# Score operands prepared two slots ahead, and value matmuls in two bursts in place of four

### What does this kernel compute?

```python
x = x + attn_a(layernorm(x))        # q, k, v, causal softmax, output projection
x = x + ffn(layernorm(x))           # mixes each row with the previous one, then:
                                    # sigmoid(xr @ Wr.T) * (relu(xk @ Wk.T) ** 2 @ Wv.T)
x = x + attn_b(layernorm(x))        # as attn_a, with rope on q and k
x = x + ffn(layernorm(x))
```

### What was edited?

Unit u+2 rather than u+1 is normalised, projected and rotated in body u, and its first term cast begins there; the rest of the split is finished in slot 0 of the next body. `xn_t` and the terms in DRAM get two buffers. The weights are read in place, without copies to `w_qkv` and `w_o`. The value matmuls of key tiles 0 and 1 follow each other at step 4, those of 2 and 3 at step 9.

```diff
-PV_AT = {2: 0, 5: 1, 8: 2, 10: 3}
+PV_AT = {4: (0, 1), 9: (2, 3)}
 ROUNDS = [
-    [(1, "xn_t", 1, 0), (2, "attn_t", -2, 0), (4, "max_t", -1, 3), (5, "oproj", -2, 0), (8, "qproj", 1, 0),
-     (10, "kproj", 1, 0)],
+    [(2, "attn_t", -2, 0), (4, "max_t", -1, 3), (5, "oproj", -2, 0)],
     [(3, "fx_t", -2, 0), (5, "max_t", 0, 0), (8, "fk", -2, 0), (10, "fr", -2, 0)],
-    [(4, "max_t", 0, 1), (7, "fv", -2, 0)],
+    [(1, "xn_t", 2, 0), (4, "max_t", 0, 1), (7, "fv", -2, 0), (8, "qproj", 2, 0), (10, "kproj", 2, 0)],
     [(1, "onat", -1, 0), (3, "max_t", 0, 2), (5, "onat", -1, 1), (7, "onat", -1, 2), (9, "onat", -1, 3),
      (11, "vproj", 1, 0)],
 ]
...
-        xn_t = sb("xn_t", [P, SEQ])
+        xn_t = [sb(f"xn_t{i}", [P, SEQ]) for i in range(2)]
-        terms_d = nc.dram_tensor("terms", (2, len(Q_TERMS), P, SEQ), BF16).ap()
+        terms_d = nc.dram_tensor("terms", (2, 2, len(Q_TERMS), P, SEQ), BF16).ap()
...
+        def weight(v, k):
+            at = (layer_of(v) * 4 + k) * DM
+            return w_all[:, at:at + DM]
...
 # SyncE, send_terms
-                    sp.wait_ge(aug_in[g], due(sp, v * 32))
+                    sp.wait_ge(aug_in[g], due(sp, (v - 1) * 32))
 # SyncE, body
                 fetch_terms(u, 1)
                 put_max(u - 1, 3)
-                swap(u + 1)
+                send_terms(u + 1)
                 fetch_terms(u, 2)
                 put_max(u, 0)
-                load_wo(u - 1)
                 fetch_terms(u, 3)
                 put_max(u, 1)
-                send_terms(u + 1)
+                swap(u + 2)
+                fetch_terms(u + 1, 0)
                 put_max(u, 2)
-                fetch_terms(u + 1, 0)
-                load_w(u + 2)
 # TensorE, body
                         if i in PV_AT:
-                            times_v(*pv_group(u, s), PV_AT[i])
+                            for kt in PV_AT[i]:
+                                times_v(*pv_group(u, s), kt)
 # ScalarE, body
-                        if (s, i) in ((1, 11), (2, 1)):
-                            cast_part(u + 1, 0, s - 1)
-                        if s == 2 and i in (5, 7):
+                        if (s, i) == (3, 11):
+                            cast_part(u + 2, 0, 0)
+                        if (s, i) == (0, 1):
+                            cast_part(u + 1, 0, 1)
+                        if s == 0 and i in (5, 7):
                             cast_part(u + 1, 1, i // 2 - 2)
-                        if s == 3 and 4 <= i < 4 + TILES and active(u + 2):
+                        if s == 1 and 4 <= i < 4 + TILES and active(u + 2):
 # VectorE, body
-                        if s == 1 and i in (0, 1):
-                            rotate_cos(u + 1, i)
+                        if s == 3 and i in (0, 1):
+                            rotate_cos(u + 2, i)
-                        if s == 2 and 2 <= i < 2 + TILES:
-                            first_stats(u + 2, i - 2)
-                        if s == 2 and i == 6:
+                        if s == 0 and 1 <= i < 1 + TILES:
+                            first_stats(u + 2, i - 1)
+                        if s == 0 and i == 5:
                             mean_var(u + 2, 0)
 # GpSimd, body: rest(u + 1) from slot 2 to slot 0, rotate from (u + 1, slot 1)
 # to (u + 2, slot 3), inv_std(u + 2, 0) from slot 3 to slot 1
...
```

More of the change, by code:

```diff
@@ L108, in build @@
         w_all = sb("w_all", [P, LAYERS * 4 * DM])
-        w_qkv = sb("w_qkv", [P, 3 * DM])
-        w_o = sb("w_o", [P, DM])
         w_ffn = sb("w_ffn", [P, 3 * DM])
@@ L171, in build @@
         x_ready = sem("x_ready")
-        w_in, wo_in, swap_in = sem("w_in"), sem("wo_in"), sem("swap_in")
+        swap_in = sem("swap_in")
         aug_in = [sem(f"aug_in{g}") for g in range(GROUPS)]
@@ L245, in _ @@
             load_x(1, x_in[1])
-            sp.wait_ge(w_all_in, 16)
             sp.wait_ge(setup, SETUP)
[L249 to L262, removed]
             def swap(v):
@@ L287, in send_terms @@
                         else parts[:, part:part + n, side, :]
-                    sp.dma_start(terms_d[side, t0:t0 + n].rearrange("t p n -> p t n"), src).then_inc(terms_out, 16)
+                    sp.dma_start(terms_d[v % 2, side, t0:t0 + n].rearrange("t p n -> p t n"), src).then_inc(terms_out, 16)
             def fetch_terms(v, g):
@@ L295, in fetch_terms @@
                 sp.wait_ge(p2_full, due(sp, (v - 1) * (P2_UNITS * GROUPS) + P2_UNITS * (g + 1)))
-                src = terms_d.rearrange("s t (d par pair) n -> par (t d) s pair n", par=2, d=DH)
+                src = terms_d[v % 2].rearrange("s t (d par pair) n -> par (t d) s pair n", par=2, d=DH)
                 for par in range(2):
@@ L343, in _ @@
             pe.wait_ge(const_in, 32)
+            pe.wait_ge(w_all_in, 16)
             def pass1(u, g, i):
@@ L414, in shared_round @@
                         pe.wait_ge(taken["xn_t"], due(pe, v + 1))
-                        pe.wait_ge(w_in, due(pe, (v + 1) * 16))
                     w = 0 if name == "qproj" else 1
@@ L418, in shared_round @@
                         pe.wait_ge(before[0], due(pe, before[1]))
-                    last = pe.matmul(shared[:, :], w_qkv[:, tile_t(w)], xn_t[:, :], start=True, stop=True)
+                    last = pe.matmul(shared[:, :], weight(v, w), xn_t[v % 2][:, :], start=True, stop=True)
                 elif name == "vproj":
@@ L423, in shared_round @@
                     for t in range(TILES):
-                        last = pe.matmul(shared[:, tile_t(t)], xn_t[:, tile_t(t)], w_qkv[:, tile_t(2)], start=True, stop=True)
+                        last = pe.matmul(shared[:, tile_t(t)], xn_t[v % 2][:, tile_t(t)], weight(v, 2), start=True, stop=True)
                 elif name == "max_t":
@@ L445, in shared_round @@
                     pe.wait_ge(taken["attn_t"], due(pe, v + 1))
-                    pe.wait_ge(wo_in, due(pe, (v + 1) * 16))
                     if before:
@@ L449, in shared_round @@
                     for t in range(TILES):
-                        last = pe.matmul(shared[:, tile_t(t)], attn_t[:, tile_t(t)], w_o[:, :], start=True, stop=True)
+                        last = pe.matmul(shared[:, tile_t(t)], attn_t[:, tile_t(t)], weight(v, 3), start=True, stop=True)
                 elif name == "fx_t":
@@ L524, in take @@
                 if name == "xn_t":
-                    act.wait_ge(made["vproj"], due(act, v))
+                    act.wait_ge(made["vproj"], due(act, v - 1))
                     act.wait_ge(made["xn_t"], due(act, v + 1))
-                    act.copy(xn_t[:, :], shared[:, :]).then_inc(taken[name], 1)
+                    act.copy(xn_t[v % 2][:, :], shared[:, :]).then_inc(taken[name], 1)
                 elif name in ("qproj", "kproj"):
@@ L877, in body @@
                                 inv_std(u - 2, 1)
[L878 to L885, removed]
                             if i in (1, 3):
@@ L889, in body @@
                                 rest(u + 1, 1, i // 2 - 3)
+                        if s == 1:
+                            if i == 1:
+                                inv_std(u + 2, 0)
+                        if s == 2:
+                            if i == 1:
+                                square(u - 2)
                         if s == 3:
@@ L892, in body @@
                                 add_ffn(u - 2)
-                            if i == 1:
-                                inv_std(u + 2, 0)
+                            if i == 3:
+                                rotate(u + 2, 1)
+                            if i == 6:
+                                rotate(u + 2, 2)
             run(pool, body)
```

### What did one profiled run look like?

One profiled execution on the slowest core, in us unless ns is written; L12 is line 12 of the kernel. 1 busy time (PEld: TensorE's weight loads), 2 busy tenths in 40 slices (PEclk: granted clock), 3 DMA queues, 4 the chain that ended last, 5 costly groups with the idle time before them and its releaser, 6 DMA issues.

```text
span 812.1 us, 17592 instructions
## 1 busy us (share of the span) xinstructions
PE 686.1 (84%) x5568; PEld 303.7 (37%) x5568; DVE 553.5 (68%) x2510; ACT 556.6 (69%) x1217; POOL 464.6 (57%) x842
## 2 busy tenths in 40 slices
PE   2288889989898989989898989899898989899854
PEld 0123234434344334434444434334344444333233
DVE  3476877877775777867777777778777777758020
ACT  2227777877786877868787877778787878667511
POOL 2345655748483765738484766748484847535211
PEclk9999989999998999999999999999999999989785
DMA  6424242333223241332224242423323342300200
GB/s 200 126 65 130 70 128 49 113 85 102 78 64 109 69 128 48 113 81 68 91 71 129 70 128 54 135 58 103 88 70 92 70 128 70 119 26 22 82 13 14
DMA packets 58108, 70.29 MB, mean 87 GB/s; under 512 B 5792, under 2 KB 43552, under 8 KB 57888
## 3 DMA queue, kind: packets, MB, share of 16 engines
q1 hardware_dynamic: 58016, 69.16, 29.8%
HBM read 29.03 MB, written 27.26 MB: 69 GB/s over the span
## 4 chain that ended last, share of the span: by engine, by line
PE 42%; POOL 16%; DMA 12%; SPq 10%; ACT 10%; issue 6%; DVE 3%; POOLq 0%; ACTq 0%; DVEq 0%
PE pv L391 11%; DMA aug<-terms 8%; PE p L359 6%; SPq L288 6%; PE shared L419 5%; PE shared L463 4%; POOL qk_rest L847 4%; POOL parts L849 4%; PE p L375 4%; SPq L310 4%; PE shared L471 3%; DMA terms<-parts 3%; POOL probs L800 3%; ACT probs L510 3%; ACT xn L571 2%
## 5 line engine op out<-in xcount | busy, mean ns | idle before, releaser
L640 DVE CUSTOM_DVE_ANT_0 spill<-p,causal 128x128 bf16<-128x128 f32 (+3 forms) x1024 | 448.3, 485 | 161.5 <-PE p L359 159.3
L510 ACT ACTIVATE probs<-p 128x512 f32<-128x512 f32 (+2 forms) x768 | 369.2, 530 | 69.9 <-PE p L375 69.3
L800 POOL TENSOR_SCALAR_AFFINE_SELECT probs<-probs 128x512 f32<-128x512 f32 x256 | 161.6, 637 | 239.1 <-ACT probs L510 209.1
L359 PE MATMUL p<-aug 48*128 48x256 bf16 (+3 forms) x1024 | 236.1, 314 | 60.4 <-DMA aug<-terms 41.4
L375 PE MATMUL p<-aug 51*128 51x512 bf16 (+3 forms) x1024 | 226.3, 311 | 15.1 <-ACT probs L510 9.6
L391 PE MATMUL pv<-probs,v_aug 128*32 128x512 f32 (+3 forms) x2048 | 199.9, 464 | 1.0 <-ACT o_t L518 1.0
L359 PEld LDWEIGHTS p<-aug 48*128 48x128 bf16 x1024 | 70.9, 96 | 236.7 <-DVE rmax L640 121.4
L640 DVE DVE_READ_ACCUMULATOR2_ANT rmax<- 128x1 f32 x1024 | 84.7, 83 | 0.1
L375 PEld LDWEIGHTS p<-aug 51*128 51x128 bf16 x1024 | 67.9, 95 | 42.3 <-ACT probs L510 30.4
L391 PEld LDWEIGHTS pv<-probs,v_aug 128*32 128x32 f32 x2048 | 41.0, 109 | 60.2 <-issue 55.4
L438 PE MATMUL shared<-ident,o_t 128*128 128x128 f32 x256 | 42.1, 287 | 6.5 <-DVE attn L683 5.8
(11 more groups left out here) (70 smaller groups left out, 764.5 us busy)
## 6 DMA issues: line engine op xcount, KB each, us to landing
aug<-terms SPq DMA_DIRECT2D x128, 192.0 KB, 3.7
terms<-parts SPq DMA_DIRECT2D x32, 384.0 KB, 3.1
terms<-parts SPq DMA_DIRECT2D x32, 256.0 KB, 3.2
qk_sw<-qk SPq DMA_DIRECT2D x30, 256.0 KB, 3.6
terms<-parts SPq DMA_DIRECT2D x32, 128.0 KB, 3.1
aug<-nmax_t SPq DMA_DIRECT2D x256, 3.0 KB
w_qkv<-w_all SPq DMA_DIRECT2D x16, 192.0 KB, 2.2
x_sb<-in_x SPq DMA_DIRECT2D x8, 256.0 KB, 5.7
```

Source lines behind the costliest of these rows:

```text
L359: last = pe.matmul(out[:, n_, :], aug[row:row + TERM_ROWS, 0, pair, qt * P:(qt + 1) * P], aug[row:row + TERM_ROWS, 1, pair, 0:length], sta ...
L510: act.activation(dst, src, ACT.Exp).then_inc(exp_done, 1)
L640: last = dve.tensor_tensor_reduce(out=spill[:, g % 2, GH * P * (qt * (qt + 1) // 2) + j * length:GH * P * (qt * (qt + 1) // 2) + (j + 1) * ...
L800: pool.affine_select(out=blk, in_=blk, compare_op=ALU.is_ge, fill=0.0, base=0, pattern=[[0, GH], [1, P]], channel_multiplier=-1).then_inc( ...
```

### How fast was the old version?

| | |
|---|---|
| median of 3 runs | 813.87 us (809.06 to 814.45) |
| profiled execution | 814.23 us |
| its span | 812.1 us |
| TensorE busy | 686.1 us (84%) |
| ScalarE busy | 556.6 us (69%) |
| VectorE busy | 553.5 us (68%) |
| GpSimd busy | 464.6 us (57%) |
| chain that ended last | TensorE 42%, GpSimd 16%, DMA 12%, SyncE's queue 10%, ScalarE 10% |

### Faster or slower?

The kernel now needs 10.4% more time.

The changed kernel takes 895.41 us (median of 4 runs, 894.28 to 896.63). Beside it the kernel before took 811.46 us (4 runs). The ratio is 1.1042, with a 95% interval of 1.0975 to 1.1109: 84 us slower. Times are medians of runs in the fast state; a run of one experiment (888.52 us, changed kernel with bursts at 2 and 10) and one of the kernel before beside it (824.61 us) fell in a slow state and are left out.

What follows compares the result with a forecast made beforehand. It took TensorE to set the time, held up by the loop through the fetch into aug. Sum: 813.9 - 26 - 6 + 15 + 4 = 801 us, range 785 to 819.

Steps and rivals of the forecast that it cites:

- Fewer bursts save 6 us: Value matmuls, two bursts fewer per slot: 0.2 us saved per slot, only where TensorE bounds; about 0.4 a unit, 6 us.
- The loop through the fetch is taken off the path, worth 26 us: Chain through GpSimd differences, term stores and fetch into aug: TensorE's 1.74 us wait per unit goes, 26 us over 15 units.
- 15 us are given back as q waits for the gate: Slot 2: after fv, q's projection waits for VectorE's gate (0.7 us), row maximum ahead; 1 us a unit, 15 us lost.
- five queued waits: Part of the old loop between the six stores of the terms and the 3.63 us fetch into aug.
- The durations of before hold after: Unspoken, whole sum: gains and costs were priced with times from the old kernel's profile; no size given.
- VectorE's fuller slots cost 4 us: Slots 0 and 3: statistics, aggregates and rotations bunch on VectorE, about 10 us each slot; 0.3 us a unit, 4 us lost.
- at the worst the maxima starve and it ends at 830: Row maxima starve, TensorE's idle before them grows 2.5 us a unit, ending at 830 us; slower by over 1% given 0.14.

### Why was the prediction wrong?

It gave 801 us, 785 to 819, and a faster kernel as likeliest; it came to 895.41.

- **The main cause of the outcome is the two value bursts at steps 4 and 9 in place of four.** The bursts alone, put into the old kernel, cost 54.5 us (871.12 against 816.60); the changed kernel with its four bursts put back took 843.15 us instead of 895.41. At 4 and 9 the bursts leave steps 10, 11 and 0 to 3 without value matmuls. There TensorE has only short matmuls behind VectorE's row maxima and ScalarE's exponentials and normalised rows; it waits, and its granted clock falls to half. In the old kernel the place is the larger part of this: bursts of the same length at steps 2 and 10 cost 17.1 us (829.25 against 812.18), so that 37.4 of the 54.5 are the place. In the changed kernel the same move brought some 25 us (870.54).
- **"Fewer bursts save 6 us."** This step failed. The fixed part of a burst was rightly read: pairs take 1.64 and 0.79 us at full clock where the four took 1.00, 0.78, 0.57 and 0.42, so 0.34 us less per slot. But the prediction put the bursts down as work with a price, and the place in the sequence as free. The old bursts at 10 and 2 were also what TensorE did while VectorE caught up. Even in units whose clock never fell, two bursts took 48.59 us and four 46.12.
- **"The loop through the fetch is taken off the path, worth 26 us; 15 us are given back as q waits for the gate."** The first half came true: the wait for the fetch, 22.6 us between 100 and 700 us, became nothing in the changed kernel, and the stretch from the projection of v to the attention's transposes fell from 5.23 to 1.89 us a unit. (What the prediction calls five queued waits are four copies of row maxima and the fetch's own issue on SyncE's queue; no term hangs on it.) The second half failed: it counted 1 us for the wait behind the gate and nothing for the projections of q and k themselves. In slot 0 these had been free. From the output projection to the next transposes of normalised rows the old kernel takes 9.50 us with them, the changed one 9.75 without, and 9.75 with six matmuls put there whose results nobody reads. In slot 2 they are on TensorE's path: from the matmuls of fv to the next transposes of the attention output it took 4.41 us before and 7.75 after, 3.34 us more, as much as the other stretch gained (and that stretch lost a group of transposes to slot 2 as well). The wait for the gate is in it (16.2 us between 100 and 700 us, about 1.4 a unit). With q and k ahead of the gate and four bursts the kernel took 846.13 us, no less than 843.15 without that move, but at a clock that falls in every unit of both; at full clock the gate's price was not measured.
- **The earlier preparation alone was a loss.** With four bursts kept it took 843.15 us, 26.5 over the old kernel, and the clock falls once in a unit, in the stretch that the projections had left. When unread matmuls of the same 2.2 us held the clock at 1.00, it took 825.16 us, 12.2 over the old kernel of those runs; the stretch after fv is 7.25 us there.
- **"The durations of before hold after."** This assumption was not spoken out, and it carried the whole sum. In the steady part of the old kernel the mean granted clock is 0.98; in the changed one it is 0.90, and every unit has some 10 us near half clock, in which a burst of 1.64 us takes 3.14. The fall costs 2.61 us a unit: 51.20 us with it, 48.59 in the units that six unread matmuls kept at full clock. The Trainium skill, "TensorE: Matmul & The Clock Gate", section "HAM oscillation — how this bites in real kernels", describes a loop whose waits send the clock down in every iteration, so that the change of clock is paid each time. The trace agrees on the repetition, once in each unit. It differs in what came before the fall: no long wait, but several of at most 0.9 us, with TensorE busy 3.39 us of 5.02.
- **"VectorE's fuller slots cost 4 us; at the worst the maxima starve and it ends at 830."** The direction of the worst case was right and its size was not. The wait behind the row maxima went from 12.4 to 23.6 us in 600, about 1.1 us more per unit instead of the 2.5 assumed, a sixth of what a unit lost. Either part of the change brings it: with four bursts put back the wait was 23.5 us, with the bursts alone in the old kernel 18.9. What VectorE's fuller slots cost by themselves was not measured.

In sum, a unit grew from 44.47 to 51.20 us: 1.65 by the earlier preparation at full clock, 2.47 by the two bursts at full clock, 2.61 by the fallen clock. This rests on the unread matmuls costing nothing where they stand, as the 9.75 us with and without them say; a run at full clock without added work wasn't made. The parts are those of one unit and not shares of the 84 us, since in some of the old kernel's units the clock falls too (45.1 us in the mean).

### What carries over to other kernels?

When matmuls are moved or bundled, look at what is left for TensorE in the stretch they leave, and at who it waits for there: the work moved away may have been what covered the wait and held the clock. Work in a stretch whose length another engine sets is free there and is paid where it is moved to. Price a change of order at both clock levels, and read the clock in fine stretches of a unit, as a mean over the run hides one fall per unit. Put dense matmul work next to the steps that wait for other engines, and not all where the matmul work is dense already.

### What was not expected of the hardware?

- More work made three kernels faster: four matmuls in a unit whose results nobody reads brought the changed kernel with four bursts from 843.15 to 825.16 us and the clock from 0.93 to 1.00; the old one with two bursts went from 871.12 to 857.58, and with six the changed one from 895.41 to 878.36.
- Where the clock falls in every unit, the unit's length hardly followed the work: 51.2 us with and without two added matmuls of 1.1 us, 47.8 and 47.7 us with and without a wait of 0.9 us for the gate. What was saved or added there did not reach the time; why the same lengths return is not shown.
- The clock fell though TensorE's longest single wait ahead of it was 0.9 us, with 3.39 of the last 5.02 us busy.
